# A per-sample convolution contracted over two phases: five steps of 256 columns instead of nine of 512

## The chip, the cores and the metric

The kernel runs on one core of a Trainium2 chip. Its time is the device time of one execution in microseconds (us). The core has a matrix engine (TensorE, PE in the profile; its weight loads are listed as PEld), three engines for elementwise work (VectorE as DVE, ScalarE as ACT, GpSimd as POOL), and SyncE (SP), which here only issues transfers; ACT and POOL issue some as well.

## The reference, cut to what matters

The input `x` is 64 samples of 32 channels and 512 positions; `cond_512` holds a style vector per sample. Two layers follow each other, and each adds its result to its input.

```
def layer(x, style, w, b, mw, mb, typ):
    s = style @ mw.T + mb                          # per sample and channel
    weight = SCALE * w * s[:, None, :, None]
    weight = weight * rsqrt(sum(weight**2) + EPS)
    out = conv(x, weight) + b                      # 3 taps: same | up + blur | same | blur + down
cond(x): layer four times, types same, upsample, same, downsample
ffn0(t): t = (2048 rows, 512); top 4 of 16 experts by sigmoid(t @ gate_w.T) + bias, weights normalised;
         each expert: (silu(t @ Wg.T) * (t @ Wu.T)) @ Wd.T; plus one shared expert of the same form
ffn1(t): t @ W_base.T + b_base + the top 2 of 8 experts of rank 16, weighted by a normalised softmax
x = x + ffn0(cond0(x));  out = x + ffn1(cond1(x))
```

There is no nonlinearity inside `cond`, so the four convolutions of a sample are one convolution with nine taps, 32 x 32 channels each, whose weights depend on the sample. Only the positions at the two ends of a row differ.

## The kernel before, in words

Rows are kept as 128-row groups: four samples by 32 channels, 16 groups `g` (NG), handled in NB = 8 passes of two. Every fp32 product is made of three products of a high and a low part (`PARTS`, line 353): high by high, high by low, low by high.

For each sample the nine taps are composed backwards, from the last layer to the first (`back2`, `back1`, `back0` on PE, lines 660 to 686). ACT takes each intermediate result out of PSUM as its high part (`a3_high` to `a0_high0`, lines 499 to 536), and DVE makes the low part (`a3_low` to `a0_low0`, lines 582 to 613). In layer 0 the result goes straight into `kernel0` (tile `composite`), as the diagonal blocks of a 128 x 128 matrix for each tap: eight small ACT copies and eight DVE operations for two groups. In layer 1 the taps of all 16 groups are first made compactly (`kernels1`), and `place_kernel` (line 543), four ACT copies, puts a group's blocks into `kernel0`.

`apply` (line 688) is the convolution of one group: 9 taps x 3 parts = 27 matmuls with 128 x 128 weights and 512 columns, where the columns are the row `xin` shifted by the tap. `conv_rows` on ACT (line 560) scales the result into `crow`, one copy for the inner positions and one for the ends, which are computed apart (`ends_sums`, `ends_evict`, lines 727 and 755). `turn_rows` (line 698) transposes `crow`, and `xt_high_of` / `xt_low_of` take the transposed tile out.

The order on each engine is written out by hand; semaphores connect the engines.

- First convolution loop (layer 0, i = 0 to 7). PE (line 1047): `back2` of the next pass, `apply` of the even group, `ranks` of pass i-2, `turn_rows` of pass i-1, `back1`, `apply` of the odd group, `gate` of pass i-1, twice `back0`. DVE makes the low parts, chooses the experts (`choose`, line 1396) and computes each row's slot (`place_rows`, line 1416). SP loads rows (`load_x`, line 381) and writes the result to DRAM (`keep_crow`, line 385). POOL loads and splits the first expert weights and scatters the rows to their experts.
- Expert tiles: 16 of the shared expert, then 80 routed ones. POOL loads an expert's weights (a package, `load_pack`, line 1790) and splits them into parts (line 1798).
- Second convolution loop (layer 1). First the compact taps of all groups, beside `combine` (line 1635), which gathers and weights the expert results of eight groups on DVE. Then i = 0 to 8 (PE at line 1218): `turn_rows` of the pass before, `apply` of the even group, the products of `ffn1`, `apply` of the odd group, `turn_low`. In passes 0 to 3 `combine` still makes two groups each (`SUMS`, line 351), and passes 1, 3 and 5 also make the ends of four groups. SP's order per pass (line 472): `load_x1` of the next two groups, the sums, residuals, output.

## Time and profile before

| | |
|---|---|
| median of three runs | 1077.68 us (1075.36 to 1078.84) |
| the profiled execution | 1079.13 us, its span 1077.3 us |
| mean granted TensorE clock | 0.951 of full speed |
| busy share of the span | PE 91%, PEld 75%, DVE 45%, POOL 38%, ACT 36% |
| DMA | 160.96 MB in 67179 packets, mean 149 GB/s |

The span runs from the first to the last recorded instruction. A row of grouped instructions gives the count, the busy time in us, the mean duration of one in ns, and the idle time just before them with what ended most of it. A row of the timeline gives the start and the duration in us, the engine and line, the operation, output and input tiles, the size, the count of the instructions drawn together, and in brackets the idle time before and what ended it.

### The profile page before, as it was taken

The numbers are of one execution on the slowest core, as the hardware profiler recorded it, in microseconds if no ns is written. First come the engines' busy times: TensorE is split into PE (matmuls) and PEld (weight loads), VectorE is DVE, ScalarE is ACT, GpSimd is POOL, SyncE is SP. The second block draws the span as 40 slices with busy tenths as digits, with TensorE's granted clock in tenths as the row PEclk, the third lists the DMA queues.
The fourth block names the chain that finished last, engine by engine and source line by source line (L and its number), as shares of the span: only waits on it lengthen the run. The fifth ranks groups of instructions, "written<-read, shape, count | busy, mean of one in ns | idle before, by whom it ended". The sixth has DMA issues, their size and how long they took to land.

```text
span 1077.3 us, 16888 instructions
## 1 busy us (share of the span) xinstructions
PE 977.1 (91%) x4926; PEld 809.9 (75%) x4927; DVE 483.5 (45%) x1305; ACT 386.7 (36%) x831; POOL 412.6 (38%) x340
## 2 busy tenths in 40 slices
PE   6899998988998999999799999999687988789997
PEld 6778887877776777777577777777587767668886
DVE  6735666534462423232232232322298655354455
ACT  3334343322333333333233333333245332325331
POOL 4312365556582233084996600000357524400010
PEclk9889999987999999999899999999799888889999
DMA  6501345456874454556565333333457624521121
GB/s 158 179 30 40 109 146 215 160 216 243 293 244 156 158 158 115 157 178 213 196 217 175 97 115 99 107 107 117 130 186 238 221 108 166 195 78 60 59 78 58
DMA packets 67179, 160.96 MB, mean 149 GB/s; under 512 B 12736, under 2 KB 12736, under 8 KB 64448
## 3 DMA queue, kind: packets, MB, share of 16 engines
q1 hardware_dynamic: 37920, 64.69, 20.9%
q0 software_dynamic: 15392, 70.56, 18.8%
q10 hardware_dynamic: 13824, 25.17, 6.1%
q8 instruction: 23, 0.38, 0.1%
q14 instruction: 20, 0.16, 0.1%
HBM read 100.55 MB, written 59.83 MB: 149 GB/s over the span
## 4 chain that ended last, share of the span: by engine, by line
PE 73%; DVE 15%; DMA 3%; ACT 3%; issue 2%; POOL 2%; SPq 1%; ACTq 0%; POOLq 0%; DVEq 0%
PE bank L639 55%; PE bank L649 5%; PE bank L1096 4%; DVE csum L1642 4%; DVE A L580 2%; DVE composite L580 2%; PE bank L1114 2%; PE bank L752 2%; PE bank L657 1%; DMA x_rows<-csum 1%; POOL pack L1798 1%; DMA xrow<-x_rows 1%; ACT composite L533 1%; PE bank L703 1%; PE bank L658 1%
## 5 line engine op out<-in xcount | busy, mean ns | idle before, releaser
L639 PE MATMUL bank<-pack,xT 128*128 (+1 forms) x1344 | 366.2, 413 | 16.9 <-DVE yo L1714 7.6
L639 PEld LDWEIGHTS bank<-pack,xT 128*128 128x128 f32 x1344 | 243.5, 192 | 63.6 <-issue 9.9
L639 PE MATMUL bank<-xin,composite 128*128 128x512 f32 x864 | 218.2, 411 | 13.2 <-DVE composite L580 13.2
L639 PEld LDWEIGHTS bank<-xin,composite 128*128 128x128 f32 x864 | 168.3, 197 | 53.6 <-DVE composite L580 15.2
L639 PE MATMUL bank<-pack,zT 128*128 (+1 forms) x576 | 151.7, 399 | 7.0 <-DVE zT L1587 6.8
L1582 DVE TENSOR_TENSOR xT<-bank,xT 128x512 fp32r<-128x512 f32 x96 | 66.3, 692 | 190.3 <-ACT xT L877 188.0
L639 PEld LDWEIGHTS bank<-pack,zT 128*128 128x128 f32 x576 | 105.8, 189 | 37.7 <-issue 9.3
L649 PE MATMUL bank<-A,back_taps 128*128 128x224 f32 (+2 forms) x720 | 110.3, 314 | 22.7 <-DVE A L580 16.8
L649 PEld LDWEIGHTS bank<-A,back_taps 128*128 128x128 f32 x720 | 103.7, 207 | 26.6 <-DVE A L580 15.3
L567 ACT ACTIVATE crow<-bank,beta,scl 128x506 f32<-128x506 f32 x32 | 24.8, 775 | 220.3 <-PE bank L639 156.3
L1795 POOL CAST pack<-rawp 128x1552 fp32r<-128x1552 f32 (+1 forms) x32 | 40.9, 1277 | 152.0 <-DVE xin L624 59.6
L892 ACT ACTIVATE ty<-bank 128x512 f32<-128x512 f32 x96 | 57.4, 598 | 109.6 <-PE bank L639 109.6
L1798 POOL TENSOR_TENSOR pack<-rawp,pack 128x1552 fp32r<-128x1552 f32 (+1 forms) x32 | 93.2, 2912 | 3.5
L1911 POOL DMA_INDIRECT gath<-tile_y,yslot x64 | 66.3, 1036 | 71.3 <-DVE csum L1642 48.6
L1592 DVE TENSOR_TENSOR z<-bank,sg 128x256 f32<-128x256 f32 x96 | 40.8, 425 | 90.3 <-ACT sg L887 90.3
L1848 POOL DMA_INDIRECT sorted_x<-prow,slot x64 | 62.1, 970 | 48.5 <-DMA prow<-token_x 31.4
L1889 POOL TENSOR_TENSOR csum<-csum,gath 128x512 f32<-128x512 f32 x16 | 20.7, 1295 | 142.5 <-DMA gath<-token_y 142.4
L887 ACT ACTIVATE sg<-bank 128x256 f32<-128x256 f32 x96 | 36.9, 385 | 101.6 <-PE bank L639 101.6
L877 ACT ACTIVATE xT<-bank 128x512 fp32r<-128x512 f32 x96 | 57.1, 596 | 42.5 <-ACT ty L892 37.5
L1894 POOL TENSOR_TENSOR res<-res,bb 128x512 f32<-128x512 f32 x16 | 20.2, 1283 | 119.0 <-DMA res<-x_rows 119.0
L1587 DVE TENSOR_TENSOR zT<-bank,zT 128x256 fp32r<-128x256 f32 x96 | 40.4, 421 | 46.1 <-ACT zT L882 46.1
L1096 PE MATMUL bank<-con,tin 128*128 128x128 f32 x384 | 60.2, 281 | 0.2 <-issue 0.2
(286 smaller groups left out, 1134.2 us busy)
## 6 DMA issues: line engine op xcount, KB each, us to landing
tin<-sorted_x SPq DMA_DIRECT2D x80, 256.0 KB, 3.1
tile_y<-ty ACTq DMA_DIRECT2D x80, 256.0 KB, 3.5
rawp<-in_packs POOLq DMA_DIRECT2D x13, 1552.0 KB, 7.7
raw<-in_packs POOLq DMA_DIRECT2D x5, 1552.0 KB, 8.7
xrow<-in_x SPq DMA_DIRECT2D x16, 256.0 KB, 2.6
token_x<-crow SPq DMA_DIRECT2D x16, 256.0 KB, 2.2
prow<-token_x POOLq DMA_DIRECT2D x16, 256.0 KB, 3.4
tin<-token_x SPq DMA_DIRECT2D x16, 256.0 KB, 3.2
```

Of the source, the lines that this page charges most:

```text
L580: return dve.scalar_tensor_tensor(out=dst, in0=src, scalar=scale, in1=high.bitcast(F), op0=MUL, op1=SUB)
L639: mm = pe.matmul(dst, lhs(p), rhs(q), start=start and k == 0, stop=stop and k == n - 1)
L649: mm = pe.matmul(dst, lhs(p), rhs(q), start=k == 0, stop=k == n - 1, skip_group_check=True)
L877: act.activation(xT[:, u, 0, :, :].rearrange("p c t -> p (c t)"), bank[6 + u][:, :], ACT.Copy)\
L892: act.activation(ty[:, u, :], bank[4 + u][:, :], ACT.Copy).then_inc(s_ty, 1)
L1096: mm = pe.transpose(bank[6 + u][:, j * P:(j + 1) * P], tin[:, u, j * P:(j + 1) * P], ident)
L1582: tt(xT[:, u, 1, :, :].rearrange("p c t -> p (c t)"), bank[6 + u][:, :], xT[:, u, 0, :, :].rearrange("p c t -> p (c t)").bitcast(F), SUB). ...
L1642: ins = dve.scalar_tensor_tensor(out=csum[:, u, :], in0=gath[:, u, k, :], scalar=wnow[:, u, k:k + 1], in1=csum[:, u, :], op0=MUL, op1=ADD)
L1795: pool.tensor_copy(pack[:, place(m), 0, cols], raws[RAW[m]][:, cols]).then_inc(s_pk_hi, 1)
L1798: ins = pool.tensor_tensor(pack[:, place(m), 1, cols], raws[RAW[m]][:, cols], pack[:, place(m), 0, cols].bitcast(F), SUB)
L1848: pool.indirect_dma_start(out=xs, out_offset=bass.IndirectOffsetOnAxis(ap=slot[:, g, k:k + 1], axis=0), in_=prow[:, u, :], in_offset=None) ...
L1911: pool.indirect_dma_start(out=gath[:, u, k, :], out_offset=None, in_=ys, in_offset=bass.IndirectOffsetOnAxis(ap=yslot[:, g, k:k + 1], axis ...
```

## The change

The convolution is computed on two phases, the even and the odd columns of a row. A matmul contracts over 2 phases x 2 samples x 32 channels and gives 2 samples x 2 output phases x 32 channels, 256 columns each. Nine taps reach over five such steps, so a group takes 2 pairs of samples x 5 steps x 3 parts = 30 matmuls of 256 columns. The weights have the high and low part of each value side by side, and a weight load reads every second element.

For this, a group's row is loaded twice, the second copy shifted by one column (`both_phases`). The taps of a group are taken out compactly by one ACT copy and one DVE operation, and eight DMAs (`place_kernel`, 32 partitions x 5 runs of 512 B each) put them into `kernel0`: issued by SP for even groups and by ACT for odd groups in layer 0, by SP in layer 1. `out_scales` arranges the output scales and biases by sample, phase and channel, 16 small copies a layer. The edge results are spread the same way by eight DVE copies. `conv_rows` takes seven copies and a wait for the seven rows of work. The convolution's result keeps even and odd columns apart; `keep_crow` writes it back in order with four DMAs, and the transposed tile `xT`, the rows of the gate weights and of the packages follow the order (first half of the features even, second half odd). A package is therefore loaded with four DMAs for each section of rows and one for the rest: five for most, nine for the last, instead of one. `x_high`, `turn_rows` and `a0_low` are adapted in the same way without a change in their number of instructions. The order in the first loop changes on PE, DVE, ACT and SP as shown.

```diff
-REACH = 4
-XW = L + 2 * REACH
+REACH, PH = 2, L // 2
+XW = PH + 2 * REACH
+STEPS5 = 5
+PART2 = 2 * C
+TAPROW = (K0 + 2) * PART2
...
-        kernel0, kernel0_at = at("composite", [P, 2, 2, K0, P], R)
+        kernel0, kernel0_at = at("composite", [P, 2, 2, STEPS5, 2, 2 * PART2], R)
...
+        def place_kernel(eng, c, g):
+            u = g % 2
+            if g > 1:
+                eng.wait_ge(s_conv[c], g - 1)
+            else:
+                eng.wait_ge(s_blank, 1 + c)
+            hold(eng, s_a0, NG * c + g + 1)
+            for pair in range(2):
+                for b in range(2):
+                    src = compact(c, g)[(2 * pair + b) * C:(2 * pair + b + 1) * C, :]
+                    for q in range(2):
+                        first = (1 - q) * PART2
+                        eng.dma_start(kernel0[64 * q + C * b:64 * q + C * b + C, u, pair, :, b, :].bitcast(F),
+                                      src[:, first:first + STEPS5 * 2 * PART2]
+                                      .rearrange("p (d n) -> p d n", d=STEPS5).bitcast(F))\
...
+            def both_phases(dst, rows, loaded):
+                for q in range(2):
+                    sp.dma_start(dst[64 * q:64 * q + 64, :, 0:L - q], rows.rearrange("(a p) l -> p a l", a=2)[:, :, q:L])\
+                      .then_inc(loaded, 16)
...
             def load_x(g):
-                sp.wait_ge(s_xl[0], g - 1)
-                sp.dma_start(xrow[:, g % 2, :], a["x"][g]).then_inc(s_x[0][g % 2], 16)
+                sp.wait_ge(s_xl[0], g)
+                both_phases(xrow, a["x"][g], s_x0)
             def keep_crow(g):
                 sp.wait_ge(s_crow[0], g + 1)
-                sp.dma_start(xtok[g * P:(g + 1) * P, :], crow[:, g % 2, :]).then_inc(s_saved[g % 2], 16)
+                rows = xtok[g * P:(g + 1) * P, :].rearrange("(a b c) t -> b c a t", a=2, b=2)
+                for b in range(2):
+                    for p in range(2):
+                        k = (2 * b + p) * C
+                        sp.dma_start(rows[b, :, :, p * PH:(p + 1) * PH],
+                                     crow[k:k + C, g % 2, :].rearrange("c (a t) -> c a t", a=2)).then_inc(s_saved[g % 2], 16)
+            load_x(1)
+            load_x(2)
             for u in range(2):
-                load_x(2 + u)
+                place_kernel(sp, 0, u)
...
+                    if 2 * i + 3 + u < NG:
+                        load_x(2 * i + 3 + u)
                     keep_crow(2 * i + u)
-                    if 2 * i + 4 + u < NG:
-                        load_x(2 * i + 4 + u)
+                    if i + 1 < NB and u == 0:
+                        place_kernel(sp, 0, 2 * i + 2)
...
                         load_x1(2 * i + 2 + u)
+                if i + 1 < NB:
+                    place_kernel(sp, 1, 2 * i + 2)
                 for g in SUMS.get(i, ()):
                     summed(g)
...
+        def a0_high(act, c, g):
+            act.wait_ge(s_p0, c * NG + g + 1)
+            if c == 0 and g > 1:
+                act.wait_ge(s_placed[0][g % 2], 128 * (g // 2))
+            act.activation(taps_of(c, g, 0), bank[4 + g % 2][:, 0:K0 * C], ACT.Copy,
+                           scale=mod_s[:, c, 0, g:g + 1]).then_inc(s_a0h, 1)
...
+        def out_scales(act, c):
+            for pair in range(2):
+                for b in range(2):
+                    rows = slice((2 * pair + b) * C, (2 * pair + b + 1) * C)
+                    for p in range(2):
+                        to = slice((2 * b + p) * C, (2 * b + p + 1) * C)
+                        act.activation(out_scale[to, c, 0, pair, :], scl[rows, c, 3, :], ACT.Copy)
+                        ins = act.activation(out_scale[to, c, 1, pair, :], beta[rows, c, :], ACT.Copy)
+            ins.then_inc(s_vec[c], 1)
+            act.wait_ge(s_vec[c], 1)
...
-            act.activation(crow[:, u, 3:L - 3], bank[u][:, 3:L - 3], ACT.Identity,
-                           scale=scl[:, c, 3, g:g + 1], bias=beta[:, c, g:g + 1])
-            act.activation(both_ends(crow, u, 3), edges[:, c, :, :, g], ACT.Copy).then_inc(s_crow[c], 1)
+            halves = crow[:, u, :].rearrange("p (a t) -> p a t", a=2)
+            for pair in range(2):
+                ins = act.activation(halves[:, pair, 1:PH - 1], bank[u][:, pair * PH + 1:(pair + 1) * PH - 1], ACT.Identity,
+                                     scale=out_scale[:, c, 0, pair, g:g + 1], bias=out_scale[:, c, 1, pair, g:g + 1])
+            ins.then_inc(s_inner[c], 1)
+            act.activation(halves[:, :, 0:PH:PH - 1], edges_p[:, c, 0::2, :, g].rearrange("p e a -> p a e"), ACT.Copy)
+            act.wait_ge(s_inner[c], g + 1)
+            for b in range(2):
+                for p, at_ in ((0, 1), (1, PH - 2)):
+                    rows = slice((2 * b + p) * C, (2 * b + p + 1) * C)
+                    ins = act.activation(halves[rows, :, at_], edges_p[rows, c, 1, :, g], ACT.Copy)
...
-            act.activation(xT[:, u, 0, :, :].rearrange("p c t -> p (c t)"), bank[6 + u][:, :], ACT.Copy)\
-               .then_inc(s_xth[c], 1)
+            for h in range(2):
+                ins = act.activation(by_phase(xT[:, u, 0, :, :], h), turned(u, h), ACT.Copy)
+            ins.then_inc(s_xth[c], 1)
...
-            pe.wait_ge(s_a0, g + 1) if c == 0 else pe.wait_ge(s_placed, g + 1)
+            pe.wait_ge(s_placed[c][u], 128 * (g // 2 + 1))
             pe.wait_ge(s_xl[c], g + 1)
             if g > 1:
                 pe.wait_ge(s_crow[c], g - 1)
-            products(pe, bank[u][:, :],
-                     [(lambda p, n=n: kernel0[:, u, p, n, :], lambda q, n=n: xin[:, u, q, 2 * REACH - n:2 * REACH - n + L])
-                      for n in range(K0)]).then_inc(s_conv[c], 1)
+            for pair in range(2):
+                mm = products(pe, bank[u][:, pair * PH:(pair + 1) * PH],
+                              [(lambda p, d=d: kernel0[:, u, pair, d, :, :].rearrange("k b n -> k (b n)")[:, p::2],
+                                lambda q, d=d: xin[:, u, q, pair, 2 * REACH - d:2 * REACH - d + PH])
+                               for d in range(STEPS5)])
+            mm.then_inc(s_conv[c], 1)
...
-                dve.tensor_scalar(dst, dst, vec[:, c, 1, 3:4], None, ADD).then_inc(s_edges, 1)
+                dve.tensor_scalar(dst, dst, vec[:, c, 1, 3:4], None, ADD).then_inc(s_edge, 1)
+                dve.wait_ge(s_edge, j + 1)
+                flat = edges[c][:, :, :, g0:g0 + G].rearrange("p e t g -> p (e t) g")
+                for pair in range(2):
+                    for b in range(2):
+                        rows = slice((2 * pair + b) * C, (2 * pair + b + 1) * C)
+                        for p in range(2):
+                            to = slice((2 * b + p) * C, (2 * b + p + 1) * C)
+                            ins = dve.tensor_copy(edges_p[to, c, :, pair, g0:g0 + G], flat[rows, p::2, :])
+                ins.then_inc(s_edges, 1)
...
+                if 0 < i < NB:
+                    place_kernel(act, 0, 2 * i + 1)
+                if n < NB:
+                    x_high(act, 0, 2 * i + 2)
+                    a1_high(act, n)
...
+                    a0_high(act, 0, 2 * n)
+                    x_high(act, 0, 2 * i + 3)
...
+            out_scales(act, 1)
...
-                    place_kernel(act, k - 4)
...
-                    place_kernel(act, 2 * i + 2)
...
+                if n < NB:
+                    if i > 2:
+                        pe.wait_ge(s_ranked, i - 2)
+                    back1(pe, n)
                 if i > 1:
-                    ranks(i - 2, 3, (224, 480))
+                    pe.wait_ge(s_logit, i - 1)
                 if i > 0:
                     for u in range(2):
                         turn_rows(pe, 0, 2 * i - 2 + u)
                 if n < NB:
-                    if i > 1:
-                        pe.wait_ge(s_ranked, i - 1)
-                    back1(pe, n)
+                    back0(pe, 2 * n)
                 apply(pe, 0, 2 * i + 1)
                 if i > 0:
                     gate(i - 1)
                 if n < NB:
-                    for u in range(2):
-                        back0(pe, 2 * n + u)
-            ranks(NB - 2, 3, (224, 480))
+                    back0(pe, 2 * n + 1)
+                if i > 1:
+                    ranks(i - 2, 3, (224, 480))
...
+                    a0_low(dve, 0, 2 * n)
+                    x_low(dve, 0, 2 * i + 3)
+                if i > 0:
                     logits()
                 if n < NB:
-                    for u in range(2):
-                        a0_low0(dve, 2 * n + u)
+                    a0_low(dve, 0, 2 * n + 1)
+                if i > 1:
+                    routing[i - 2][2](3, (224, 480))
                 if i > 0:
...
-                pool.dma_start(raws[RAW[m]], whole(m)).then_inc(s_raw[RAW[m]], 16)
+                to, sections = raws[RAW[m]], [(0, L)]
+                if m == NPACK - 1:
+                    sections.append((HC * L, NA))
+                end = 0
+                for at_, n in sections:
+                    end = at_ + HC * n
+                    of = a["packs"][m, :, at_:end].rearrange("p (j n) -> p j n", n=n)
+                    for p in range(2):
+                        for v in range(2):
+                            pool.dma_start(to[64 * v:64 * v + 64, at_ + 2 * p * n:at_ + (2 * p + 2) * n]
+                                           .rearrange("r (h n) -> r h n", n=n), of[p::2, v::2, :]).then_inc(s_raw[RAW[m]], 16)
+                pool.dma_start(to[:, end:PACK], a["packs"][m, :, end:PACK]).then_inc(s_raw[RAW[m]], 16)
```

## Rows read from the trace of the kernel before

**Rows 1.** The page: busy time of each engine, share and number of instructions.
```profile
PE 977.1 (91%) x4926; PEld 809.9 (75%) x4927; DVE 483.5 (45%) x1305; ACT 386.7 (36%) x831; POOL 412.6 (38%) x340
```
**Rows 2.** Stages: length; busy PE, PEld, DVE, ACT, POOL; granted clock, DMA share, GB/s.
```profile
58.00:243.20 185.20, 170.10 (x957) 146.49 (x955) 96.03 (x272) 72.50 (x160) 78.94 (x78) 0.97 0.38 134
346.20:757.00 410.80, 399.49 (x1921) 313.58 (x1919) 124.52 (x252) 153.39 (x321) 152.60 (x75) 0.99 0.47 146
838.50:1060.00 221.50, 199.88 (x959) 166.43 (x960) 108.67 (x351) 73.54 (x160) 58.30 (x51) 0.92 0.33 114
```
**Rows 3.** The page's costliest groups: the convolution products.
```profile
L639 PE MATMUL bank<-xin,composite 128*128 128x512 f32 x864 | 218.2, 411 | 13.2 <-DVE composite L580 13.2
```
**Rows 4.** Timeline of PE, one pass of the first loop.
```profile
151.19 6.57 PE L639 MATMUL bank<-xin,composite 128*128 128x512 f32 x27 [1.66 <-DVE composite L580]
...
159.69 2.41 PE L649 MATMUL bank<-A,back_taps 128*128 128x256 f32 x18
161.93 6.43 PE L639 MATMUL bank<-xin,composite 128*128 128x512 f32 x27
168.20 0.18 PE L657 MATMUL bank<-gateT,xT 128*128 128x32 f32 x1
...
169.91 3.82 PE L649 MATMUL bank<-A,back_taps 128*128 128x224 f32 x27
175.39 6.57 PE L639 MATMUL bank<-xin,composite 128*128 128x512 f32 x27 [1.66 <-DVE composite L580]
```
**Rows 5.** Timeline of ACT and DVE in the same pass.
```profile
159.38 0.77 ACT L567 ACTIVATE crow<-bank,beta,scl 128x506 f32<-128x506 f32 x1 [6.13 <-PE bank L703]
160.05 0.20 ACT L569 ACTIVATE crow<-edges 128x6 f32<-128x6 f32 x1
171.19 4.05 ACT L533 ACTIVATE composite<-bank,mod_s 32x288 fp32r<-32x288 f32 x8 [0.45 <-PE bank L649]
173.24 4.23 DVE L580 SCALAR_TENSOR_TENSOR composite<-bank,mod_s,composite 32x288 fp32r<-32x288 f32 x8 [2.77 <-ACT composite L533]
177.50 0.18 DVE L1399 TENSOR_SCALAR sc<-tg 128x32 f32<-128x32 f32 x1
...
181.79 0.37 DVE L1413 TENSOR_REDUCE picked<-hot 128x32 f32<-128x128 f32 x1
```
**Rows 6.** The page's costliest groups: an eviction of 256 columns on ACT.
```profile
L887 ACT ACTIVATE sg<-bank 128x256 f32<-128x256 f32 x96 | 36.9, 385 | 101.6 <-PE bank L639 101.6
```
**Rows 7.** Timeline of SP in the same pass: one issue of a transfer.
```profile
160.28 0.34 SPq L387 DMA_DIRECT2D token_x<-crow  x1
```
**Rows 8.** SP's queue (packets, MB, share): whole span, then window 4 to 14 us.
```profile
q1 hardware_dynamic: 37920, 64.69, 20.9%
...
DMA packets 4766, 2.26 MB, mean 226 GB/s; under 512 B 4208, under 2 KB 4208, under 8 KB 4728
...
q1 hardware_dynamic: 4766, 2.26, 93.7%
```
**Rows 9.** Busy times of the pass, columns as in rows 2.
```profile
151.00:175.00 24.00, 22.54 (x133) 19.60 (x133) 14.12 (x43) 10.17 (x24) 9.90 (x11) 1.00 0.49 177
```
**Rows 10.** Timeline of POOL: the last of the scatters of padding.
```profile
312.13 0.96 POOL L1869 DMA_INDIRECT sorted_x<-zero,padi  x1 [0.30 <-issue]
```
**Rows 11.** Timelines of PE and POOL: a package between two short experts.
```profile
532.36 2.92 PE L639 MATMUL bank<-pack,xT 128*128 x6 [6.02 <-POOL pack L1798]
521.12 0.55 POOL L1791 DMA_DIRECT2D raw<-in_packs  x1 [0.30 <-POOL pack L1798]
```
**Rows 12.** Timeline of the second loop: ACT and PE.
```profile
934.14 0.63 ACT L558 ACTIVATE xin<-xrow 128x512 fp32r<-128x512 f32 x1 [7.82 <-DMA xrow<-x_rows]
936.15 5.49 PE L639 MATMUL bank<-pack,xT 128*128 128x512 f32 x12 [6.85 <-DVE yo L1714]
959.44 1.97 PE L703 MATMUL bank<-con,crow 128*128 128x128 f32 x8 [4.74 <-DVE edges L788]
1036.10 0.66 PE L703 MATMUL bank<-con,crow 128*128 128x128 f32 x4 [0.31 <-ACT crow L569]
```

More of the change, by code:

```diff
@@ L270, in build @@
         s_p0, s_a0h, s_a0 = sem("a0_sums"), sem("a0_high"), sem("a0_ready")
-        s_placed = sem("kernel_placed")
+        s_placed = [[sem(f"kernel_placed{c}{u}") for u in range(2)] for c in range(2)]
         s_xends = sem("x_ends_ready")
@@ L277, in build @@
         s_ranked = sem("ranks_read")
-        s_x = [[sem(f"x_loaded{c}{u}") for u in range(2)] for c in range(2)]
+        s_x0 = sem("x_loaded")
+        s_x1 = [sem(f"x1_loaded{u}") for u in range(2)]
         s_xh = [sem(f"x_high{c}") for c in range(2)]
@@ L283, in build @@
         s_crow = [sem(f"crow_ready{c}") for c in range(2)]
+        s_vec = [sem(f"out_scales{c}") for c in range(2)]
+        s_edge = sem("ends_summed")
+        s_inner = [sem(f"rows_inner{c}") for c in range(2)]
         s_xt = [sem(f"xt_bank{c}") for c in range(2)]
@@ L471, in _ @@
                     load_x1(g)
+                    place_kernel(sp, 1, g)
             for i in range(NB + 2):
@@ L1321, in _, with around @@
             clear_pads()
+            def around(taps):
+                for n in (0, (K0 + 1) * PART2):
+                    dve.memset(taps[:, :, n:n + PART2].bitcast(F), 0.0)
             def square_sums(c):
```

203 lines of the change are left out of this document (99 added, 104 removed).

## The prediction

> **What bounds the kernel now.** I read the page's busy shares, then the stages, then one pass of the first convolution loop, then the waits before TensorE in the second. TensorE is busy for 977.1 of 1077.3 us, the next engine for 483.5 [rows 1]. The change touches three stages [rows 2]: the first convolution loop (58.0 to 243.2, TensorE busy 170.1 of 185.2), the expert tiles only through their packages (399.5 of 410.8), and the second convolution loop (838.5 to 1060, 199.9 of 221.5). So in both loops TensorE is nearly the bound, and the convolution products are 864 matmuls and 218.2 us of it [rows 3].
>
> One pass of the first loop [rows 4] lasts from 151.19 to 175.39, 24.2 us for two groups. The second `apply` runs from 161.93 to 168.20: 27 matmuls of 512 columns, 232 ns each. The 18 matmuls of 256 columns start at 159.69 and the next piece at 161.93: 124 ns each. The 16 tiny gate products take 168.20 to 169.91, 107 ns each: no pair of weight load and matmul is cheaper than that. The only hole in the pass is 1.66 us, a wait on DVE's composite.
>
> **The products.** An `apply` becomes 2 pairs x 5 steps x 3 parts = 30 matmuls of 256 columns. At 124 ns that is 3.73 us for 6.27: 2.54 us less, 32 times, 81 us in all if TensorE alone decided. Two things stand against passing that on.
>
> First, the weights are now read with a step of two elements (high and low parts lie interleaved). No row of before loads weights so. From below 107 ns, as with the tiny products: hidden, since the 124 ns hold; a gain below that I exclude, because the 256 columns are still to be streamed. From above twice the load, 214 ns: 30 x 0.214 = 6.42 us, no gain. I take 124, because each load still brings 128 columns and rows 4 show loads hidden behind matmuls of this width.
> The Trainium skill (SBUF — State Buffer, the paragraph on cachelines) says that SBUF is read at full rate as long as a 16-byte line is hit twice in succession. A step of 8 bytes hits each line just twice; by that rule the sum stays as I have it, a larger step would have made the rival below the forecast. No run here shows it yet.
>
> Second, what TensorE waits for.
>
> **First loop.** Composite: ACT's eight copies of 32 rows (4.05 us) and DVE's eight (4.23) [rows 5] become two each; the 128x256 eviction costs 385 ns [rows 6], so about 1 us each. The wait of 1.66 us goes. What is late next: the taps must now be carried by 8 DMAs per group (32 partitions x 5 runs of 512 B, 1280 packets) and TensorE waits for their landing. An issue takes 0.34 us of its queue [rows 7], so 2.7 us for 8 (3.1 with some waiting). Half go from SP, behind `load_x` and `keep_crow` (which grow to 2 and 4 DMAs: 20 issues, 7 us of SP per pass), half from ACT's own stream.
>
> ACT per pass: -4.05 + 1 for the composite, + 2.7 for issuing, and `conv_rows` grows. It was 0.77 + 0.20 [rows 5]; now two halves at 0.385, five small ones at 0.20 and a wait: about 1.9, +0.95 twice. `xt_high` in halves: four at 0.385 instead of two 128x512 copies at 0.63 [rows 12], +0.3. Sum about +2 on 10.2 busy [rows 9], of some 20: ACT does not bound by load.
>
> Order in the pass, from its start, with rows 4 and 5: `back2` 1.6, `apply` to 5.4; `back1` wants A2, which DVE makes only after `place_rows` and `choose`. `choose` takes 4.7 us (177.50 to 182.16 [rows 5]) and used to end in the shadow of a 6.3 us `apply`; it starts now after `ranks`, at the pass's end, and ends near 6. So `back1` starts at 6.9, 1.5 late, ends 9.2; turning rows 10.3; `back0` 11.4; `apply` 15.1; gate 16.9; `back0` 18.0; `ranks` 19.0. Pure TensorE work is 24.2 - 1.66 - 2 x 2.54 = 17.5; DVE's chain makes it 19.0. The SP placement of the next pass's first group is issued at 14.7 to 17.9 and must land by 20.6; ACT's is issued by 6 and wanted at 11.4. Both are tight by under a microsecond or two.
>
> DMA: this pass keeps the 16 engines busy 49% of 24 us [rows 9], 11.8 us. Placement adds 2560 packets. Bounds of one packet: from above, the mean of SP's queue, 0.209 x 16 x 1077.3 / 37920 = 95 ns, nearly all 2 KB [rows 8]; from below the stretch with the 4208 tiny packets, 0.937 x 160 us less 558 large at 95 = 97 us, 23 ns each [rows 8]. By bytes 512 lies a quarter of the way, 40 to 45 ns: I take 45, 7.2 us per pass. The sum, 19.0 us, is as long as the pass, so landings will slip behind pack loads and scatters. I put 1.5 us on the pass: 20.5 instead of 24.2. Eight passes: the first two and the last have no scatters or no next weights and save about 4.7, so 5 x 3.7 + 3 x 4.3 = 31 us. Bounds: 17.5 for the pass (-54) and the DMA-bound case below (+22).
> The Trainium skill (DMA: Bandwidth & Descriptors, specifications) gives 27 GiB/s per engine from 512 B on; that is an estimate of 18 ns a packet, 2.9 us a pass, by which the pass would be the 19.0 of the DVE chain and the total some 12 us lower. The trace's 95 ns for mostly 2 KB packets is above the 71 of that page.
>
> Handover to the tiles: `out_scales` of layer 1 stands before the first `xt_high` on ACT, 16 small copies at 0.20 [rows 5], 3.2 us, and the last `conv_rows` +0.95: +4. Before the loop: nothing, since ACT and DVE lose most of their two 4.1 us composite groups there and DVE gains eight edge copies of at most 0.18 [rows 5]; if the first placement lands late, 2 us.
>
> POOL: it goes on scattering until 313.1 [rows 10], TensorE reaches the first expert tile at 346.2 [rows 2]. With the first loop faster TensorE arrives near 319. The scatters follow DVE's slots, which come sooner too; even if they didn't move they end before it. So I cost them at nothing; the cover is 33 us before the change, and if TensorE arrived at 305 with the scatters unmoved, 8 us and the first gather would show.
>
> **Packages.** Each is 5 POOL DMAs instead of one (0.55 us each [rows 11]): +2.2 us on POOL, hidden while it waits for TensorE. Where two short experts follow each other TensorE already waits 6.02 us for POOL [rows 11], and the load stands between the two splits: +2.2, and I put +3 for the last package, which takes 9 DMAs.
>
> **Second loop.** Here the taps are all made ahead and ACT's four placing copies per group vanish. Late passes: TensorE already waits 0.31 us for the second row [rows 12]; `conv_rows` makes that about 1.3. A pass gives 2 x 2.54 - 1 = 4; four passes 16, less 2.5 in the one with `ends` parts, whose DVE chain is as long as the second product. So -13.5.
> Early passes (`combine` still runs): two of them are bound elsewhere. In the fourth, ACT waits 7.82 us for a row DMA that SP issues late, and TensorE then 6.85 for the result; at its end 4.74 for the edges, the end of a DVE chain [rows 12]. `place_kernel` of odd groups stands on SP just ahead of that row load: 8 x 0.34 plus one more load DMA, +3.5, in the two passes of this kind. The edge copies add 8 x 0.18 at most behind the same DVE chain, +1, twice. The first product gives 2.5 in two passes, the second is swallowed. Net +4; tail +1.5 (two `conv_rows`). Loop: -8.
>
> **Sum:** -31 + 4 + 3 - 8 = -32 from the profiled execution's 1079.1: 1047. The median of the three runs is 1077.7, 1.4 lower, so I say 1046.
>
> **Rivals.**
> A, TensorE decides: placements land in time, and SP's order doesn't matter. For: the holes in both loops are small [rows 4, 12]. Against: DVE's chain per pass, the waits of rows 12. First loop -46 (17.5 plus 1 a pass), second -30, +4 and +1: -71, 1008.
> B, weight loads with a step cost double (214 ns): products lose 0.15 us each; first loop -6 (only the composite wait), second +5 +8 `conv_rows` +9 SP, +7: total +23, 1102, slower. It decides from 3.7 + 1 us a product, that is from about 160 ns a pair.
> C, slower by the DMA engines: at 95 ns a packet the placement takes 15.2 us a pass, with 11.8 already there 27 us instead of 24.2: first loop +22, the rest as forecast: +21, 1100. It decides where the first loop saves nothing, 24.2 - 11.8 = 12.4 us or 78 ns a packet. For: 49% share before. Against: 512 B are a quarter of 2 KB, and scatters can lag without harm.
> D, the two sides nearly cancel (SP's queue worse in loop two, first loop 22): 1077.
>
> **Chances.** Forecast 0.58 (own range 1024 to 1068), A 0.18, B 0.09, C 0.09, D 0.06. No change is what lies within 0.3% (3 us) of 1077.7, about what repeats can tell. Faster: forecast, A and a third of D, 0.78; same, the rest of D, 0.04; slower, B and C, 0.18. Range 1000 to 1088: it reaches past A, and leaves out most of B and C.
>
> **What would show it.** Right: `apply` at 3.7 us in 30 matmuls; a pass of the first loop near 20 us with TensorE waiting on the placed composite or on A2; the expert tiles within 4 us of before; in the second loop larger waits on result and edges. Wrong: a product of 5 us or more at full clock (B); DMA share near 1 and placements landing 8 us after issue (C); POOL's padding scatters later than TensorE's first expert tile; or granted clock falling in the loops, which now have less TensorE work per wait (0.97 and 0.92 of full speed now [rows 2]).

## The result and the profile after

The changed kernel takes 1097.03 us (median of 4 runs, 1087.52 to 1106.47); the kernel before took 1076.52 in the runs beside it. The ratio is 1.0167, with a 95% interval of 1.0088 to 1.0246: slower, by 0.9% to 2.5%, and outside the predicted range. One of its four runs, the 1106.47, is in a slower state and is left out of the ratio. The runs spread wider than those of before (1071.53 to 1078.84). Part of that is the first loop: in four profiles with the same code for it (this one, e1, e2 and e5) it took 171.7, 162.0, 162.2 and 172.0 us, so a difference of up to 10 us there between two profiles says nothing by itself. The profiled execution took 1097.81 us, its span is 1096.0.

The page, busy times (as in [rows 1]), the convolution products (as in [rows 3]), and SP's and ACT's queues (packets, MB, share of 16 engines):

```profile
PE 911.8 (83%) x5022; PEld 781.5 (71%) x5023; DVE 460.2 (42%) x1335; ACT 361.6 (33%) x943; POOL 459.9 (42%) x416
...
q1 hardware_dynamic: 80976, 89.46, 31.2%
...
q10 hardware_dynamic: 23680, 29.76, 7.8%
...
L713 PE MATMUL bank<-xin,composite 128*128 128x256 f32 x960 | 139.6, 309 | 28.8 <-DMA composite<-kernels 26.6
```

The products became 78.6 us cheaper (218.2 before), and TensorE's busy time fell by 65.3 us. But its idle time in the span rose from 100.2 to 184.2 us, by 84. That is the whole result: a saving of 65 on TensorE, 84 of new waiting. Where it arose is seen by stage. Each stage runs between the same events in both kernels: first and last product of a convolution loop, first product of a routed expert, end of the tiles.

| stage | before | after | difference | forecast |
|---|---|---|---|---|
| to the first product | 58.1 | 58.4 | +0.3 | 0 |
| first convolution loop | 185.1 | 171.7 | -13.4 | -31 |
| handover, with the shared expert's tiles | 105.8 | 113.3 | +7.4 | +4 |
| routed expert tiles | 407.5 | 409.4 | +1.9 | +3 |
| compact taps of layer 1 | 81.9 | 88.7 | +6.8 | 0 |
| second convolution loop and tail | 238.8 | 254.5 | +15.7 | -8 |

The forecast was -32 in all, the profile has +18.7. Of the 50.7 us between them 23.7 lie in the second loop with its tail, 17.6 in the first, 6.8 in the compact taps and 3.4 in the handover.

The two loops in the view by stretches, columns as in [rows 2]:

```profile
58.42:230.12 171.70, 137.24 (x994) 133.10 (x994) 71.98 (x237) 68.06 (x207) 87.11 (x90) 0.88 0.80 232
841.49:1076.54 235.05, 161.78 (x997) 147.33 (x998) 113.37 (x396) 52.27 (x187) 60.99 (x54) 0.83 0.58 164
```

In the first loop the DMA share doubled (0.38 to 0.80) and the granted clock fell from 0.97 to 0.88. In the second loop TensorE has 36.5 us less work than before and takes 15.4 us longer.

**First loop.** TensorE in one pass, as [rows 4]:

```profile
142.02 3.89 PE L713 MATMUL bank<-xin,composite 128*128 128x256 f32 x30 [1.82 <-DMA composite<-kernels]
...
156.71 5.84 PE L713 MATMUL bank<-xin,composite 128*128 128x256 f32 x30 [6.02 <-DMA composite<-kernels]
...
167.89 3.77 PE L713 MATMUL bank<-xin,composite 128*128 128x256 f32 x30
```

At full clock a product takes 3.77 us. The chain of waits counts 3.61 of it up to the next piece: 120 ns a matmul, with the weights read in steps of two. The second product waits 6.02 us for its placed taps, and behind that wait it takes 5.84 us. The chain of waits says what the wait is made of, after ACT's issues of this group:

```profile
144.82 0.72 ACTq L402
145.57 11.10 DMA composite<-kernels
156.71 5.84 PE bank L713 x30
...
168.05 3.61 PE bank L713 x30
```

The last placement lands 11.1 us after its issue began. In two other passes it is 10.82 and 11.81 us. Each of the three times POOL has just issued a package of 1.5 MB; where it has not, the landings on the chain took 2.14 and 3.86 us. The package is not alone in flight, though: from 142 to 158 us POOL's queue moved 755 packets, SP's 1605 and ACT's 1408. In e1, with the same code here, two of the three packages delayed no product. No run leaves the package out, so its part in the delay is not shown. The passes last 17.7, 19.8, 24.9, 21.2, 25.9, 21.7 and 25.2 us, from first product to first product.

**Second loop.** TensorE's waits, longest in total first (us in total, times, longest), before and after:

```profile
PE bank L703 <- DVE edges L788: 9.9, 3, 4.8
PE bank L639 <- DVE yo L1714: 7.6, 2, 6.8
PE bank L752 <- DVE ends_y L766: 2.4, 1, 2.4
PE bank L703 <- ACT crow L569: 1.8, 5, 0.5
```

```profile
PE bank L713 <- DVE yo L1813: 29.0, 5, 14.4
PE bank L781 <- DVE edges_p L875: 18.7, 3, 8.8
PE bank L781 <- ACT crow L642: 11.8, 5, 7.3
PE bank L831 <- DVE ends_y L845: 11.0, 1, 11.0
```

These four grew from 21.7 to 70.5 us. That is 48.8 of the 51.9 us by which TensorE's idle time in the loop grew; less the 36.5 of work that it lost, the 51.9 are the loop's 15.4.

By passes, from the first product of one to the first product of the next, the loop took 17.2, 37.2, 26.0, 42.2, 25.0, 27.5 and 23.0 us before, and 22.9, 45.6, 31.5, 47.7, 24.1, 26.4 and 20.6 after. The four passes with sums grew by 25.1 us; the three behind them shrank by 4.3, and the end of the loop by 5.3.

The longest wait, in the chain of waits:

```profile
940.35 5.53 DMA x_rows<-csum
...
948.76 0.59 SPq L402
949.39 1.38 SPq L402
...
954.40 0.60 SPq L402
955.10 0.62 SPq L419
955.76 5.82 DMA xrow<-x_rows
961.60 0.67 ACT xin L611
...
962.90 0.69 DVE yo L1813
963.64 4.44 PE bank L713 x12
```

A sum of two groups must be stored before SP goes on; then SP issues eight placements (948.76 to 955.0), only then the next row's load, which lands after 5.82 us; ACT and DVE make the product's input from it, and the result that TensorE waits for stands behind that on DVE. The kernel before has the same chain in the same pass, without the placements:

```profile
918.49 5.17 DMA x_rows<-csum
...
926.52 7.59 DMA xrow<-x_rows
...
936.15 5.49 PE bank L639 x12
```

From the storing of the sum to the product it is 17.7 us there and 23.3 us here. The 6.3 us of placements account for the difference; the load itself landed sooner than before (5.82 us for 7.59).

### The profile page after: what moved, and what is told of

The parts are those of the page before. It is cut to its first block, busy times and chain, and to the rows that moved or that the text cites. A ratio compares the mean times of both kernels' runs of the same rounds, so it can differ in the third digit from the quotient of the medians.

```text
span 1096.0 us, 17657 instructions
## 1 busy us (share of the span) xinstructions
PE 911.8 (83%) x5022; PEld 781.5 (71%) x5023; DVE 460.2 (42%) x1335; ACT 361.6 (33%) x943; POOL 459.9 (42%) x416
## 4 chain that ended last, share of the span: by engine, by line
PE 60%; DMA 12%; DVE 11%; SPq 6%; POOL 3%; issue 3%; ACT 3%; ACTq 3%; DVEq 0%; POOLq 0%
PE bank L713 45%; PE bank L723 4%; PE bank L1191 4%; DMA composite<-kernels 4%; DVE csum L1741 3%; SPq L402 3%; DMA xrow<-x_rows 3%; DMA x_rows<-csum 2%; ACTq L402 2%; PE bank L1209 2%; PE bank L831 1%; POOL pack L1909 1%; DMA gath<-tile_y,yslot 1%; PE bank L731 1%; POOL gath L2022 1%
## 5 line engine op out<-in xcount | busy, mean ns | idle before, releaser
L713 PE MATMUL bank<-pack,xT 128*128 (+1 forms) x1344 | 370.0, 416 | 42.2 <-DVE yo L1813 29.0
L713 PEld LDWEIGHTS bank<-pack,xT 128*128 128x128 f32 x1344 | 246.1, 194 | 90.3 <-DVE yo L1813 29.7
L713 PE MATMUL bank<-xin,composite 128*128 128x256 f32 x960 | 139.6, 309 | 28.8 <-DMA composite<-kernels 26.6
L713 PEld LDWEIGHTS bank<-xin,composite 128*128 128x128 f32 x960 | 135.3, 221 | 31.9 <-DMA composite<-kernels 29.0
L723 PE MATMUL bank<-A,back_taps 128*128 128x224 f32 (+2 forms) x720 | 119.0, 327 | 33.9 <-DVE A L662 27.0
L723 PEld LDWEIGHTS bank<-A,back_taps 128*128 128x128 f32 x720 | 110.5, 217 | 38.4 <-DVE A L662 25.6
L1906 POOL CAST pack<-rawp 128x1552 fp32r<-128x1552 f32 (+1 forms) x32 | 39.6, 1238 | 105.9 <-PE bank L713 48.2
L2000 POOL TENSOR_TENSOR csum<-csum,gath 128x512 f32<-128x512 f32 x16 | 20.8, 1297 | 147.2 <-DMA gath<-token_y 147.1
L696 DVE TENSOR_TENSOR xin<-xrow,xin 128x512 fp32r<-128x512 f32 x24 | 18.2, 760 | 132.1 <-ACT xin L611 132.1
L2005 POOL TENSOR_TENSOR res<-res,bb 128x512 f32<-128x512 f32 x16 | 20.5, 1296 | 116.3 <-DMA res<-x_rows 116.3
L634 ACT ACTIVATE crow<-bank,out_scale 128x254 f32<-128x254 f32 x64 | 32.5, 560 | 110.3 <-PE bank L713 89.9
```

The costliest lines, as they stand in the source:

```text
L713: mm = pe.matmul(dst, lhs(p), rhs(q), start=start and k == 0, stop=stop and k == n - 1)
L723: mm = pe.matmul(dst, lhs(p), rhs(q), start=k == 0, stop=k == n - 1, skip_group_check=True)
```

## Experiments

Times are medians, ratios are against the kernel before in the same session. Except for e8 and e11 every edit is made on the changed kernel or on the experiment named.

**e1: placement of layer 1 from ACT.**

```diff
-                if i + 1 < NB:
-                    place_kernel(sp, 1, 2 * i + 2)          # and 2 * i + 3 behind store_out, 0 and 1 behind load_x1
...
                     x_high(act, 1, 2 * i + 2)
+                    place_kernel(act, 1, 2 * i + 2)         # 2 * i + 3 behind low_high, 0 and 1 behind their x_high
```

> The changed kernel with one edit: the eight placement DMAs of each layer-1 group are issued from ACT, at the places where ACT placed the taps before, and no longer from SP. Packets and bytes stay. Theory Q (in layer 1 the placements cost by standing in SP's queue ahead of the sums and the row loads): the stretch of compact taps falls from 88.7 back to about 82 us, the second loop and tail from 254.5 to about 235, TensorE's waits for result, edges and ends_y there from 58.7 us to under 25; time about 1070. Rival B (the added DMA traffic itself slows the loads and gathers): waits and stretch stay within 5 us, time 1092 to 1100. Rival A (issuing costs ACT 0.63 us each, 10 us a pass, and ACT becomes late instead): waits for crow and xin grow, time above 1090.

Measured: 1090.26 us, ratio 1.0139 (1.0088 to 1.0189). The profiled execution, 1077.21 us, is the fastest of the four by 12 us. In it the second loop took 229.4 us for 235.1 and the compact taps 87.6 for 88.7: 7 us gained in place of about 26. The waits (columns as above):

```profile
PE bank L708 <- DVE yo L1812: 20.4, 5, 12.9
PE bank L776 <- DVE edges_p L870: 18.7, 3, 8.8
PE bank L776 <- ACT crow L637: 18.4, 6, 12.6
```

So SP's placements were part of it, but the result still comes late with no placement on SP, and ACT's issuing makes `conv_rows` late (18.4 for 11.8). Q gave 7 us of its 26, and A is nearest: 1090 us, with ACT late. B does not fall. In the four passes with sums the row loads on the chain landed after 9.47, 7.81, 7.32 and 9.51 us, for 7.89, 5.12, 6.43 and 5.82 in the changed kernel. That fits transfers that no longer stand ahead of the load and now fly beside it; no run parts the two.

**e2: another order on SP.**

```diff
                     if 2 * i + 2 + u < NG:
                         load_x1(2 * i + 2 + u)
+                    if u == 0 and 0 < i < NB:
+                        place_kernel(sp, 1, 2 * i + 1)
-                if i + 1 < NB:
-                    place_kernel(sp, 1, 2 * i + 2)
                 for g in SUMS.get(i, ()):
                     summed(g)
+                if i + 1 < NB:
+                    place_kernel(sp, 1, 2 * i + 2)
```

> The changed kernel with one edit: in SP's layer-1 loop the odd group's placement stands behind the next pass's first row load, and the even group's behind the sums of the pass. The placements of groups 0 and 1 stay where they are. Theory Q: the loop loses its long waits for the result and ends_y (14.4, 11.0, 9.2 us), some 20 us, the stretch of compact taps stays at 88; time about 1077. Rival B (traffic): within 5 us of 1097. Rival A' (the placements, now later in the queue, are late for their products): TensorE's waits move to the placed composite, 3 us or more per pass, time 1090 or more.

Measured: 1103.31 us, ratio 1.0199 (1.0119 to 1.0279), second loop 248.2 us. A' holds: the wait for the result goes (2.3 us), and another takes its place:

```profile
PE bank L713 <- DMA composite<-kernels1a: 49.8, 3, 20.7
```

Behind the sums the placement waits for DVE as the rows did. SP is one queue; whatever stands behind a sum takes the sum's time.

**e3: a package in one DMA.**

```diff
-                to, sections = raws[RAW[m]], [(0, L)]
...
+                pool.dma_start(raws[RAW[m]], a["packs"][m, :, :]).then_inc(s_raw[RAW[m]], 16)
```

> The changed kernel with one edit: a package is loaded with one DMA again, so the rows of the weights that multiply the convolution's result come in the old order and the output is not the reference's (same instructions otherwise). Theory P (the placements of the first loop land 11 to 12 us late because five smaller package DMAs share the engines with them): first loop 171.6 us falls to about 160, waits for the composite from 24 to under 10 us; time about 1085. Rival T (the package's bytes are in the way, however cut): the two late landings stay over 8 us, time 1092 to 1100; POOL saves 2.2 us per package, which shows only between short experts, about 2 us.

Measured: 1091.27 us, ratio 1.0122 (1.0077 to 1.0167). The first loop took 169.5 us, the wait for the composite 22.0 us with the longest at 7.5, and two placements still landed 11.84 and 11.48 us after their issue began. Rival T as far as the cut goes: into how many DMAs the package is cut does not matter to the placements. That its bytes do is not shown. The routed expert tiles came down from 409.4 to 407.6.

**e4: no placement in layer 0 from group 2 on.**

```diff
-                    if i + 1 < NB and u == 0:
-                        place_kernel(sp, 0, 2 * i + 2)
...
-                if 0 < i < NB:
-                    place_kernel(act, 0, 2 * i + 1)
```

> The changed kernel with the placement DMAs of layer 0 left out from group 2 on (later groups use the taps of groups 0 and 1, so the output is not the reference's): it prices all of placing in the first loop, the queues' time and the packets. Theory D (placing is what keeps the first loop at 171.6 us): a pass falls to the 17.5 to 19 us of the products and DVE's chain, first loop 145 to 152, time about 1072 to 1077, with the package of 1.5 MB still in flight but nothing waiting for it. Rival V (DVE's routing chain or POOL's scatters bind instead): first loop 160 or more, or the first expert tile no earlier than 335 us because the scatters end at the same time; time 1085 or more.

Measured: 1060.37 us, ratio 0.9841 (0.979 to 0.9892). The first loop:

```profile
61.79:198.77 136.98, 127.47 (x994) 125.57 (x994) 73.22 (x237) 68.32 (x207) 78.12 (x80) 0.95 0.66 198
```

Theory D, and more than it said: 34.7 us less in the loop than in the profile of the changed kernel (25 to 35 less than in the four with the same code), passes of 15.1 to 19.2 us but for one of 22.8. With the taps out of the way the clock is back at 0.95, and the handover at 105.1. Placing layer 0 costs 37 us of the whole, more than the 13.4 us that the loop gained.

**e5: layer 1 with early rows.** Row loads of layer 1 go one pass ahead, in front of the sums; groups 0, 1 and the odd ones are placed by ACT copies in mid pass.

```diff
+            load_x1(2)
             for i in range(NB + 2):
-                    if 2 * i + 2 + u < NG:
-                        load_x1(2 * i + 2 + u)
+                    if 2 * i + 3 + u < NG:
+                        load_x1(2 * i + 3 + u)
...
+        def copy_kernel(act, c, g):                          # waits as in place_kernel
...
+                        ins = act.activation(kernel0[64 * q + C * b:64 * q + C * b + C, u, pair, :, b, :],
+                                             src[:, first:first + STEPS5 * 2 * PART2]
+                                             .rearrange("p (d n) -> p d n", d=STEPS5).bitcast(F), ACT.Copy)
...
+                if 0 < i < NB:                               # behind x_high(act, 1, 2 * i + 2)
+                    copy_kernel(act, 1, 2 * i + 1)
```

> The changed kernel with layer 1 rearranged and layer 0 untouched: each row load of layer 1 is issued one pass earlier, ahead of the sums that SP waits for; groups 0, 1 and the odd groups are placed by eight ACT copies in mid pass and no longer by DMAs; even groups stay on SP's DMAs, ahead of the sums. Theory C (four passes of the second loop go at the pace of the chain sums on DVE, row load behind them on SP, ACT, DVE, so that TensorE's shorter products only lengthen its waits): the waits for the result (20 to 29 us before this edit) fall under 8, second loop from 229 to 235 us down to about 210, compact taps 83 to 88; time about 1068. Rival E (the edge chain with its copies and the sums on DVE set the pass whatever SP does): the waits for result only change into waits for edges and ends_y, loop 225 or more, time 1085 or more. Rival X (eight ACT copies of 640 elements cost more than they save): ACT late, waits for crow above 10 us.

Measured: 1067.99 us, ratio 0.9888 (0.9819 to 0.9957). Compact taps 83.0, second loop 212.9 us: theory C in size. The wait for the result fell to 13.9, not under 8; those for the edges stayed:

```profile
PE bank L797 <- DVE edges_p L891: 18.6, 3, 8.8
PE bank L729 <- DVE yo L1832: 13.9, 4, 11.0
PE bank L797 <- ACT crow L658: 10.9, 4, 7.7
PE bank L729 <- DMA composite<-kernels1a: 8.1, 1, 8.1
```

The edit does two things at once, early rows and copies, and no run parts them on the changed kernel; e8 has the early rows alone, on the kernel before.

**e6: odd groups of layer 0 by copies.**

```diff
-                    place_kernel(act, 0, 2 * i + 1)
+                    copy_kernel(act, 0, 2 * i + 1)
```

> The changed kernel with one edit in the first loop: the odd groups' taps are placed by eight ACT copies (32 partitions x 640 elements) in place of the eight DMAs that ACT issued. ACT's time is about the same (8 x 0.74 estimated from 0.69 for 576 elements, against 8 x 0.63 of issuing); what goes is the landing and 1280 packets per pass. Theory D (landings of 11 us behind a package's bytes are what the loop waits for): waits for the composite from 24 to under 8 us, first loop 150 to 155, time about 1070. Rival V (ACT in sequence, or DVE's routing, sets the pass): first loop 160 or more, the waits move to DVE A and crow; time 1085 or more.

Measured: 1078.89 us, ratio 1.0017 (0.9987 to 1.0046), first loop 155.1 us (7 to 17 less than in the four profiles), the waits for the composite 11.0 us. Theory D for the loop, though the waits stayed above 8; the whole came out 9 us above its forecast. ACT's row in the timeline:

```profile
139.44 5.96 ACT L421 ACTIVATE composite<-kernels 32x640 fp32r<-32x640 f32 x8
```

Eight copies take 5.96 us of ACT and nothing lands later; issuing eight DMAs took 5.3 to 6.7 us of it (six of them 4.61 in the same pass of the changed kernel), and their landing came up to 12 us later.

**e7: e5 and e6 together, and e8: early rows in the kernel before.** e8 has the edit of the row loads alone.

> Both edits together (odd groups of both layers by ACT copies, row loads of layer 1 a pass earlier). If the two are independent: first loop 150 to 155, second loop about 210; time 1040 to 1050, which would be faster than the kernel before and near the predicted one. If they share a limit: not under 1065.

> The kernel before with one edit: the row loads of layer 1 are issued one pass earlier, ahead of the sums. Theory C (the chain also sets those passes in the kernel before, with 7.6 us of waits for the result and 2.4 for ends_y): these waits go, 5 to 10 us saved, time about 1068. Rival (in the kernel before TensorE's own work covers the chain): within 3 us of 1077.

Measured: e7 1045.63 us, ratio 0.9713 (0.9665 to 0.9761); e8 1069.35, ratio 0.9922 (0.9897 to 0.9948). The second loop of each, e7 first (columns as in [rows 2]):

```profile
815.55:1025.07 209.52, 155.72 (x998) 142.47 (x998) 112.77 (x396) 92.99 (x243) 61.02 (x54) 0.86 0.57 162
```

```profile
834.41:1045.02 210.61, 195.32 (x949) 162.93 (x950) 107.13 (x349) 71.43 (x154) 59.21 (x52) 0.94 0.36 120
```

e7 lands where the prediction put the change, for other reasons. And this pair is the sharpest answer on the second loop: 39.6 us less TensorE work, and the same length. By passes, e7 has 28.6, 31.6, 22.0, 42.8, 20.7, 26.7, 20.8 us and e8 17.7, 31.4, 26.0, 38.5, 25.0, 27.5, 23.0. The short product pays in passes that TensorE fills (25.0 to 20.7, 23.0 to 20.8), in the third (26.0 to 22.0), and by 5.3 at the loop's end. It is lost again in the first, where TensorE waits 7.9 us for group 2's placement, and in the fourth, with sums and edges; the second is as long in both.

**e9: edges first, and e11: the kernel before so ordered.** On e7 (and on e8 the second edit alone):

```diff
                         load_x1(2 * i + 3 + u)
+                    if u == 0 and i + 1 < NB:
+                        place_kernel(sp, 1, 2 * i + 2)     # was behind both row loads
...
+                if i in ENDS:
+                    ends_evict(dve, link, ENDS[i], 3)
                 for g in SUMS.get(i, ()):
                     combine(g)
-                if i in ENDS:
-                    ends_evict(dve, link, ENDS[i], 3)
```

> The kernel of e7 with two more edits in layer 1: on DVE the edges of a pass (with their eight copies) are taken ahead of the sums of two groups instead of behind them, and SP issues the even group's placement ahead of the second row load. Theory C2 (the waits for edges of 8.8 and 8.4 us in two passes are 6.9 us of sums and 1.6 us of copies standing ahead on DVE): these two waits fall to 1.5 to 3 us, 12 us in all; the wait for the placed group 2 falls from 7.9 to about 4; second loop from 209.5 to about 195; time about 1030. Rival S (the sums that are put back by 2 to 3 us a pass are the slower chain): the waits move to the result or to ends_y, gain under 5 us, time 1040 or more.

> The kernel before with both orders of layer 1: row loads a pass earlier and edges ahead of the sums. It tells what two-phase convolution itself is worth in the second loop once the order is equal. Theory C2: the two waits of 4.8 us for edges go, loop 210.6 down to about 202, time about 1061. If e9's loop is about 195, the shorter products (39 us less TensorE work there) are worth some 7 us of it.

Measured: e9 1038.97 us, ratio 0.9649 (0.9623 to 0.9675), faster than both kernels; e11 1064.8, ratio 0.9909 (0.9878 to 0.9939). Second loops 198.0 and 209.9 us. TensorE's waits there, e9:

```profile
PE bank L729 <- DVE yo L1832: 20.1, 4, 10.2
PE bank L797 <- ACT crow L658: 8.8, 5, 4.2
PE bank L797 <- DVE edges_p L891: 4.4, 3, 1.5
...
PE bank L729 <- DMA composite<-kernels1a: 2.4, 1, 2.4
```

C2 holds for the edges (18.6 to 4.4) and for group 2 (7.9 to 2.4), and half of it goes into the result (12.5 to 20.1), as S said: loop 198, not 195. The whole took 1039 us, not 1030: beside the loop, the compact taps took 85.8 us for 81.0 in e7's profile. In e11 all went there: the waits for edges fell to 0.9 us, those for the result rose to 14.2, and the loop stayed at 209.9, not 202. So with equal orders two phases are worth 11.9 us in the second loop, and the two kernels differ by 25.8 us. In the first loop they differ by 28.5 (156.7 and 185.2); handover, routed expert tiles and compact taps give 18.0 of it back.

**e10: e9 without any placement DMA in layer 0.** Even groups are copied by ACT too, behind `x_high(act, 0, 2 * i + 3)`.

> e9 with the even groups of layer 0 also placed by ACT copies (none by DMA from group 2 on). Theory D (what is left between 156 us and the 137 us without placing is still landings and DMA load): first loop 140 to 147 us, 10 to 15 us under e9. Rival V (5.9 us more of ACT in each pass delay the rows and the routing): first loop 156 us or more, time at or above e9's.

Measured: 1061.2 us, ratio 0.9859 (0.9842 to 0.9876). The first loop took 179.7 us for 156.7 in e9: rival V. ACT's second 6 us in each pass cost more than the DMAs that they replaced; 12.7 us of TensorE's waits there are for ACT's copies, at a DMA share of 0.53 for 0.73.

## Why the prediction was wrong, point by point

- **The products** were right: 3.61 us for a forecast of 3.73, and 78.6 us off the group for a forecast of 81. The step of two elements in the weights costs nothing that the trace shows; rival B fell. The Trainium skill's rule on 16-byte lines (SBUF — State Buffer, in the part on the port swizzle) agrees: with a step of 8 bytes the matmul took 120 ns, for 124 without a step.
- **"An issue takes 0.34 us of its queue, so 2.7 us for 8"**: this failed. Eight placements took 5.1 to 6.2 us on SP and 5.3 to 6.7 on ACT, 0.60 and 0.63 each at the median. The 0.34 of [rows 7] was an issue of 128 whole rows; these have 32 partitions by five runs. The price came from a row of another shape. On SP in the second loop this alone doubled the delay that was put at 3.5 us.
- **A packet at 45 ns** was too dear, not too cheap. ACT's queue gained 9856 packets and 19.8 us of 16 engines, 32 ns each, nearly all of them placements. SP's gained 43056 packets at 43 ns, but with 1 KB and 2 KB runs among them; its 512 B packets alone took 32 ns in the trace as well. So the price of a packet is not what failed. The Trainium skill (DMA: Bandwidth & Descriptors, Specifications) gives the 18 ns worked out in the prediction; the measurement is nearly twice that and decides.
- **"I put 1.5 us on the pass"**: this is the step that failed in the first loop. The text had the sum of DMA time as long as the pass, and then priced the lag as small. What counts is not the mean share but the last landing in the fullest stretches: 10.8 to 11.8 us. Whether the package or the rest of the traffic makes it so late stays open. e3 shows that the cut of the package is not at fault, e6 that without the odd landings the loop falls to 155, e4 that without any it falls to 137. The forecast had 20.5 us a pass; the last five of the changed kernel took 21.2 to 25.9. (The sum for the loop also slips by 1 us: three passes said to save 4.7 are counted at 4.3.) Rival C had this mechanism with another condition, 78 ns a packet. Its sign came, landings of over 8 us; its size, 22 us more in the loop, did not. The Trainium skill (DMA: Bandwidth & Descriptors, Issuing engines are not separate DMA queues) says that DMAs from SP, ACT and POOL run interleaved on the same 16 engines, and the trace agrees: while the placement was on its way from 145.57 to 156.67, all three queues moved packets. It adds that issuing is usually small beside the transfer; here it was not, 5.3 us and more for eight on ACT.
- **DVE's chain at 19.0 us a pass** was right in size. In e4, where no placement is waited for, the passes take 15.1 and 16.4 us while there is little routing, then 17.6, 18.6, 19.0, 22.8 and 19.2. Whether DVE sets them is not shown.
- **"Early passes ... net +4", loop -8**: this is the step that failed in the second loop, wrong by 24 us, the largest part. The four passes with sums took 25.1 us more, not 4; the late ones, put at -13.5, gave nearly 10 with the end of the loop. I took two passes as bound elsewhere, and priced only the issue, at half its length, and the copies added to that chain. All four passes with sums go at the pace of the chain: sums on DVE, their storing, SP's queue, row load, ACT, DVE. Over these four e7, with the shorter products and two late steps mended, still takes 11.4 us more than e8. The steps that got longer are the placements ahead of the load (6.3 us), `conv_rows` (939.14 to 941.0, 1.9 us, as forecast) and the edges' copies (1.4 to 1.6 us). Early rows, with ACT copies for the odd groups, take 22 us of the loop away (e5), which shows this chain as the cause; what each single step costs no run shows.
- **Compact taps at nothing**: put at nothing without a reason. SP issues the placements of groups 0 and 1 between sums: 

```profile
785.50 0.33 SPq L503 DMA_DIRECT2D x_rows<-csum  x1
...
790.18 5.52 SPq L402 DMA_DIRECT2D composite<-kernels1a  x8
795.74 0.59 SPq L503 DMA_DIRECT2D x_rows<-csum  x1
```

  Moving them to ACT alone gave back 1.1 us (e1), with copies and early rows 5.7 (e5). How much of the remaining difference between runs (81 to 86 us in e7 and e9) is the landing of gathers stays open.
- **Handover +4**: 7.4 measured. The 16 `out_scale` copies took 2.6 us and stand before the first `xt_high`, as forecast. Another part was overlooked: ACT's first store of a shared expert's result (`token_y`) holds ACT for 3.83 us, for 0.40 in the kernel before, and TensorE then waits 2.60 us for `zT`:

```profile
246.04 1.08 ACT L971 ACTIVATE xT<-bank 128x512 fp32r<-128x512 f32 x2 [0.27 <-ACT out_scale L621]
...
259.27 3.83 ACTq L994 DMA_DIRECT2D token_y<-ty  x1
...
264.04 2.93 PE L713 MATMUL bank<-pack,zT 128*128 128x512 f32 x6 [2.60 <-DVE zT L1686]
```

  That issue takes 3.1 to 3.8 us in every run that places the later groups of layer 0 by DMA, and 0.40 in e4 and e10, which do not. Their handovers took 105.1 and 105.9 us. Why it is held stays open. The clock adds less than it seems: it is granted at 0.50 (1.2 GHz) for a stretch behind the loop's end in both kernels (before first), and 0.94 on the mean of the stage became 0.88:

```profile
252.00:260.00 8.00, 7.00 (x28) 6.31 (x29) 3.71 (x13) 3.23 (x5) 4.99 (x6) 0.50 0.62 223
```

```profile
239.00:247.00 8.00, 5.40 (x25) 5.00 (x25) 2.28 (x12) 3.62 (x19) 5.38 (x6) 0.50 0.73 257
```

- **Granted clock falling in the loops** was named as what would make the prediction wrong, and not priced. Of the 32 products eleven took 4.5 to 6.4 us in place of 3.8, each behind a wait or behind a piece that had waited. So most of the long waits are paid a second time, with 0.7 to 2.6 us of a slower product; two short ones, of 1.82 and 1.07 us, were not (3.89 and 3.88).
- **Expert tiles**: +1.9 for +3; the package's five issues show between short experts, as forecast. **POOL's scatters** cost nothing, as forecast: the last one went out at 304.0 us, and the first routed product was at 343.4.

## What to carry to other kernels

When the busiest engine gets a shorter job, price the stage by the next chain, not by the job: list the passes, and count the gain only in those that the engine fills. A transfer that replaces a copy is priced by its last landing in the fullest stretch and by its place in the queue of its issuer; if the issuing engine needs as long to issue it as to copy the data itself, as here (5.3 to 6.7 and 5.96 us), copying leaves nothing to land, until that engine becomes the bound (e10).

## What the runs showed of the hardware

An ACT copy of 32 partitions x 640 elements took 0.74 us, whether it stayed in its quarter of the partitions or went to another (half of the eight do); the placing copies of the kernel before, which stay in their quarter, took 0.68 for 576. Placements of 512 B runs took 32 ns a packet on the mean, and yet one group's last packets landed 11 us after their issue began in stretches where 1.5 MB of another queue were in flight, whatever the number of DMAs that carried them (e3).
